# A language-model tower on one core: third norm transposed unsplit, VectorE's and ScalarE's attention lists reordered

## The chip, the cores and the metric

One core of one Trainium2 chip runs the whole program. The metric is device time in microseconds (us) of one execution. TensorE has two clock levels, 1.2 and 2.4 GHz; a granted clock of 1.00 in the profile is the upper one.

## The reference, cut to what matters

32 sequences of 128 tokens pass two layers with width 192. The changed stage is the attention of the second layer, with the addition of the first layer's expert outputs ahead of it and the norms on both sides:

```python
h = h + _L0_ffn_ref(_layernorm(h), ...)       # expert outputs, added at the stage's start
h = h + _L1_attn_ref(_layernorm(h), Wqk, Wvk) # third norm, then this:
    qe = einsum('bsd,hed->bhse', e_s, Wqk)    # "z": 16 heads, each 192 x 192
    scores = einsum('bqd,bhkd->bhqk', e_s, qe)
    ak = softmax(scores, axis=2)              # over the queries
    ws = einsum('bhqk,bkd->bhqd', ak, e_s)
    hk = einsum('bhqd,hod->bhqo', ws, Wvk)    # 12 columns per head
h = h + _L1_ffn_ref(_layernorm(h), ...)       # fourth norm
```

## The kernel before, in words

The function attend works in substeps. One substep n is one sequence and one half of the heads (8 of 16), so there are 64 of them; c is n modulo 8, and 8 substeps (4 sequences) are one turn of the loop. c = 0, 1 are the first half of the heads for two sequences, c = 2, 3 the second half for the same two, c = 4 to 7 the next two sequences. Substeps -6 to -1 are a lead, a few after 63 a tail. Each engine has its list, written out in the same loop; semaphores couple them. Matrix operands are split in a rounded high part and the rest, the low part, and products are summed from several matmuls.

TensorE's list in a substep: scores (L1115 to L1121, even heads to bank 0, odd heads to bank 1, five matmuls each), z for the pair's use two substeps on (L1131 to L1135, six groups of five), transposes of the third norm of a sequence (L1143, at c = 0, 1, 4, 5) or of the fourth norm (L1151, L1152), weighted values of the substep before (L1161), transposes back (L1171), router (L1176, L1178), value products (L1184 to L1188).

The z matmuls read the turned tokens (tokens_turned, in the code et) of two sequences together and wait for the semaphore t3_out, which counts sequences whose tokens are turned. The count that is asked for rises at c = 2 and at c = 6; the sequence that brings it is transposed at c = 1 or 5:

```python
wait(pe, t3_out, 4 * g + HG * (slot + half + 1))
```

ScalarE's list: exponentials of the even heads (L1204, four), z's third high part in two halves (L1216, L1217), exponentials of the odd heads, z's first and second high parts (both L1214), the copy of the turned tokens (L1222) or of the fourth norm's (L1228, L1229), the copy of the weighted values (L1233).

VectorE's list: maxima of even and odd scores (L1250), third norm (L1257, L1260), fourth norm (L1266), addition of an expert's output (L1272), low parts of z (third in L1284 and L1286, then reciprocals of the sums L1291, then first and second, L1280), statistics (L1295), values times reciprocals (L1302, semaphore vz_out), copy of values (L1312), addition to the tokens (L1319), router copy (L1322), statistics of the fourth norm (L1327), and their aggregation (L1332).

GpSimd does the norms' inverse roots (L1078, L1081), splits the third norm's rows in high and low (L1088, L1090) and issues the gathers of expert outputs (L1064). The bank of the third norm's transposes is bank 6.

Of the kernel before, what the change touches and what calls it, by code (L numbers as in the profile page):

```python
# [17 lines left out]
P = 128  # L18
SEQS, S, D = 32, 128, 192
TOK = SEQS * S  # L20
DA, DB = 128, D - 128
# [950 lines left out]
def attend(nc, k, A, ctx):  # L972
# [23 lines left out]
    e3, e3s = w.take(2, 2 * P), w.take(2, 2, 2 * P)  # L996
# [14 lines left out]
    split, t3_in, t3_out, vk_in, vk_out = (sem("d_" + n) for n in ("split", "t3_in", "t3_out", "vk_in", "vk_out"))  # L1011
# [23 lines left out]
    def on(n, lo=0, hi=N):  # L1035
        return not isinstance(n, int) or lo <= n < hi
# [15 lines left out]
    def seq_ahead(g, c, lag):  # L1052

        return seq_at(g, c - lag + 6)
# [5 lines left out]
    with nc.Block() as block:  # L1060
        @block.gpsimd
        def _(pool):
# [9 lines left out]
            for g, c in substeps(pool):  # L1072
# [10 lines left out]
                q, r = seq_ahead(g, c, 1)  # L1083
                if q is not None:
                    pool.wait_ge(ln3[4], q + 1)
                    wait(pool, t3_in, q - 1)
                    pool.sem_inc(k.paced)
# [14 lines left out]
        def _(pe):  # L1102
            pe.wait_ge(vz_set, 2)
            for g, c in substeps(pe):
# [86 lines left out]
        def _(act):  # L1191
            act.wait_ge(ones_set, 2)
            for g, c in substeps(act):
# [3 lines left out]
                for i in (0, 2, 1, 3, 4):  # L1197
# [39 lines left out]
        def _(dve):  # L1237
# [6 lines left out]
            for g, c in substeps(dve):  # L1244
                n, half, j = C * g + c, (c // HG) % 2, c % HG
                par = c % 2
                if on(n):
                    for odd in range(2):
                        dve.wait_ge(s_in[odd], n + 1)
                        dve.tensor_reduce(neg[:, par, HP * odd:HP * (odd + 1)],  # L1250
                                          bank[odd][:, :].rearrange("p (a b) -> p a b", a=HP),
                                          X, ALU.max, negate=True).then_inc(maxed[odd], 1)
                q, r = seq_ahead(g, c, 1)
                if q is not None:
                    dve.wait_ge(ln3[3], q + 1)
                    wait(dve, split, 2 * q - 2)
                    dve.tensor_scalar(e3[:, r % 2, 0:D], H[:, q, :], mv[:, 0, r, 0:1], rs[:, 0, r, :],  # L1257
                                      ALU.subtract, ALU.mult)

                    dve.tensor_scalar(e3[:, r % 2, D:2 * P], H[:, q, DA:D], mv[:, 0, r, 0:1], rs[:, 0, r, :],  # L1260
                                      ALU.subtract, ALU.mult).then_inc(ln3[4], 1)
                q, r = seq_behind(g, c, 3)
                if q is not None:
                    dve.wait_ge(ln4[3], q + 1)
                    wait(dve, t4_in, q - 1)
                    dve.tensor_scalar(e4[:, r % 2, :], H[:, q, :], mv[:, 1, r, 0:1], rs[:, 1, r, :],  # L1266
                                      ALU.subtract, ALU.mult).then_inc(ln4[4], 1)
                qa, ra = seq_ahead(g, c, 0)
                if qa is not None:
                    if isinstance(qa, int):  # L1270
                        dve.wait_ge(y_dma[y_part(qa)], y_all(y_part(qa)))
                    dve.scalar_tensor_tensor(H[:, qa, :], y[:, qa, :], k.pmax[:, qa_col(qa)], H[:, qa, :],  # L1272
                                             ALU.mult, ALU.add).then_inc(hy, 1)
                for i in (2, 0, 1):
                    if on(n, -HG, N - HG):
                        zz, two = z[1 - half], slice(2 * j, 2 * j + 2)
                        b = bank[2 + i][:, :].rearrange("p (a b) -> p a b", a=2)
                        if i < 2:
                            dve.wait_ge(high_out[i], n + HG + 1)
                            dve.tensor_tensor(zz[:, 1, i, two, :], b, zz[:, 0, i, two, :], ALU.subtract  # L1280
                                              ).then_inc(z_out[i], 1)
                        else:
                            dve.wait_ge(high_out[i], 2 * (n + HG + 1))
                            dve.tensor_tensor(zz[DB:P, 2, 0, two, :], b[0:DB], zz[0:DB, 2, 0, two, :],  # L1284
                                              ALU.subtract)
                            dve.tensor_tensor(zz[0:DB, 2, 1, two, :], b[DB:P], zz[DB:P, 2, 1, two, :],  # L1286
                                              ALU.subtract).then_inc(z_out[i], 1)
                    if i == 2 and on(n):
                        for odd in range(2):
                            dve.wait_ge(exped[odd], n + 1)  # L1290
                        dve.reciprocal(rec[:, par, :], sums[:, par, :]).then_inc(recip, 1)  # L1291
                if qa is not None:
                    dve.wait_ge(hy, qa + 1)
                    dve.sem_inc(k.paced)
                    dve.bn_stats(st[:, 0, ra, :], H[:, qa, :]).then_inc(ln3[0], 1)  # L1295
                if on(n):
# [4 lines left out]
                    v = vk[:, HG * (c // 4) + j, 96 * half:96 * half + 96]  # L1301
# [4 lines left out]

# [14 lines left out]
                if q is not None:  # L1321
                    dve.tensor_copy(k.rd[:, q, :], bank[5][:, 448:448 + RD]).then_inc(r_out, 1)  # L1322
                qb, rb = seq_behind(g, c, 2)
# [4 lines left out]
                for q, r, i, lns in ((qa, ra, 0, ln3), (qb, rb, 1, ln4)):  # L1328
                    if q is not None:
                        dve.wait_ge(lns[0], q + 1)  # L1330
                        dve.sem_inc(k.paced)
                        dve.bn_aggr(mv[:, i, r, :], st[:, i, r, :]).then_inc(lns[1], 1)  # L1332
# [296 lines left out]
```

## Time and profile before

| | us |
|---|---|
| runs before | 1090.54, 1093.13, 1096.42 (median 1093.13) |
| the profiled execution, own time | 1092.47 |
| its span, first to last instruction | 1090.6 |
| attention stage in the span, from the first to the last transposes of its norms | 448 to 954 |

The profile is of one execution. The own time is what the runs are measured by; the span lies inside it. Busy times of engines overlap, and matmuls are pipelined: the time from one matmul's start to the next one's start is what it costs, not its duration.

### The profile page before, as it was taken

What the parts mean: (1) busy time and instruction counts of PE and PEld (TensorE: products, weight loads), DVE (VectorE), ACT (ScalarE), POOL (GpSimd) and SP (SyncE); (2) the same over time, 40 slices, a digit from 0 to 9 for tenths busy, and PEclk for the clock granted to TensorE, in tenths of its full rate; (3) what the DMA queues carried; (4) which work ended last, traced back from release to release, by engine and by line L of the source; (5) the groups of instructions that cost most, each with busy time, mean ns of one, the idle gap of its engine ahead of it and who ended that gap; (6) DMA issues with size and microseconds to landing.
All of it is one profiled execution on the core that took longest, in us unless ns stands there. A gap on an engine that the chain in (4) does not pass through costs nothing. (4 is left out here: it accounts for less than half of the span.)

```text
span 1090.6 us, 24923 instructions
## 1 busy us (share of the span) xinstructions
PE 995.2 (91%) x7474; PEld 899.9 (83%) x7475; DVE 619.1 (57%) x1652; ACT 594.5 (55%) x2079; POOL 268.1 (25%) x487
## 2 busy tenths in 40 slices
PE   4989999448999999499999999999999999769998
PEld 3778988448999998488888888888888988549997
DVE  2434666613111111377777777777777776576675
ACT  1324444223434343277777777777777777565562
POOL 6522455617000000356321212122121211100000
PEclk9999999859999999699999999999999999879999
DMA  7459300171111110012000000000000000000001
GB/s 183 112 187 313 96 29 28 53 202 33 41 42 41 40 40 26 18 34 56 16 2 1 0 0 0 0 0 0 0 0 0 0 1 2 1 1 30 26 26 37
DMA packets 37373, 46.70 MB, mean 43 GB/s; under 512 B 5220, under 2 KB 33086, under 8 KB 36546
## 3 DMA queue, kind: packets, MB, share of 16 engines
q1 hardware_dynamic: 24722, 30.76, 9.4%
q0 software_dynamic: 4608, 9.44, 3.2%
q10 hardware_dynamic: 7984, 5.76, 1.7%
q8 instruction: 30, 0.49, 0.2%
q14 instruction: 29, 0.24, 0.1%
HBM read 28.11 MB, written 14.75 MB: 39 GB/s over the span
## 5 line engine op out<-in xcount | busy, mean ns | idle before, releaser
L1204 ACT ACTIVATE wz_a<-bank,attend_free 128x128 f32<-128x128 f32 x512 | 181.4, 367 | 121.7 <-DVE attend_free L1250 120.1
L1131 PE MATMUL bank<-tokens_turned,wz_high_and_b 128*128 128x256 f32 x384 | 108.2, 282 | 0.7 <-ACT tokens_turned L1222 0.7
L1133 PE MATMUL bank<-tokens_turned,wz_low 128*128 128x256 f32 x384 | 108.8, 283 | 0.0
L1132 PE MATMUL bank<-tokens_turned,wz_high_and_b 128*128 128x256 f32 x384 | 108.2, 282 | 0.0
L1134 PE MATMUL bank<-tokens_turned,wz_high_and_b 128*128 128x256 f32 x384 | 108.1, 281 | 0.0
L1135 PE MATMUL bank<-tokens_turned,wz_high_and_b 128*128 128x256 f32 x384 | 107.4, 280 | 0.0
L1204 ACT ACTIVATION_READ_ACCUMULATOR wz_a<-bank,attend_free 128x1 f32 x512 | 104.3, 204 | 0.0
L937 ACT ACTIVATE turned<-bank 128x384 f32<-128x384 f32 x78 | 37.4, 491 | 119.9 <-PE bank L908 119.9
L907 PE MATMUL bank<-turned 128*128 128x128 f32 x468 | 94.8, 285 | 4.6 <-issue 2.7
L1078 POOL TENSOR_TENSOR attend_free<-attend_free,keep 128x1 f32<-128x1 f32 x64 | 12.1, 190 | 350.0 <-DVE attend_free L1332 350.0
L1284 DVE TENSOR_TENSOR z<-bank,z 64x512 fp32r<-64x512 f32 x64 | 43.8, 684 | 90.7 <-ACT z L1217 90.7
L908 PE MATMUL bank<-turned 65*128 65x128 f32 x468 | 94.4, 284 | 0.0
L1280 DVE TENSOR_TENSOR z<-bank,z 128x512 fp32r<-128x512 f32 x128 | 82.6, 686 | 13.5 <-ACT z L1214 13.3
L963 DVE COPY turned<-wide 128x768 f32 x39 | 28.1, 721 | 100.5 <-PE bank L908 96.0
L1250 DVE TENSOR_REDUCE attend_free<-bank 128x4 f32<-128x512 f32 x128 | 83.1, 675 | 2.6 <-PE bank L1121 1.3
L922 PE MATMUL bank<-wide,turned 128*128 x468 | 82.9, 327 | 0.8 <-DVE turned L969 0.8
L907 PEld LDWEIGHTS bank<-turned 128*128 128x128 f32 x468 | 75.5, 200 | 6.3 <-issue 3.3
L922 PEld LDWEIGHTS bank<-wide,turned 128*128 128x128 f32 x468 | 75.4, 191 | 1.1 <-issue 1.1
L1131 PEld LDWEIGHTS bank<-tokens_turned,wz_high_and_b 128*128 128x128 f32 x384 | 72.8, 190 | 3.6 <-ACT tokens_turned L1222 1.1
L1064 POOL DMA_INDIRECT turned<-sorted_y,keep x32 | 30.8, 963 | 180.7 <-SPq L1060 172.0
L1132 PEld LDWEIGHTS bank<-tokens_turned,wz_high_and_b 128*128 128x128 f32 x384 | 72.8, 190 | 2.6
L908 PEld LDWEIGHTS bank<-turned 65*128 65x128 f32 x468 | 74.7, 200 | 0.0
(306 smaller groups left out, 2816.5 us busy)
## 6 DMA issues: line engine op xcount, KB each, us to landing
wide<-in_w_e SPq DMA_DIRECT2D x4, 1152.0 KB
sorted_x<-wide SPq DMA_DIRECT2D x1, 3744.0 KB, 12.4
turned<-sorted_x SPq DMA_DIRECT2D x39, 96.0 KB, 1.9
sorted_y<-turned ACTq DMA_DIRECT2D x39, 96.0 KB, 1.6
wide<-in_w_e SPq DMA_DIRECT2D x4, 768.0 KB
out<-forward_free SPq DMA_DIRECT2D x32, 96.0 KB, 1.6
keep<-rows SPq DMA_DIRECT2D x16, 189.0 KB
wz_a<-in_wz SPq DMA_DIRECT2D x1, 1632.0 KB, 7.4
```

The costliest lines, as they stand in the source:

```text
L907: pe.matmul(o, w1a[:, m], xt[:, r, 0, :], start=True, stop=False)
L908: mm = pe.matmul(o, w1b[0:DB1, m], xt[0:DB1, r, 1, :], start=False, stop=True)
L922: mm = pe.matmul(bank[4][:, 0:D], ht[:, r, c, :], k.w2e[:, e, c, :], start=(c == 0), stop=(c == FC - 1))
L1131: pe.matmul(o, wz[:, 0, m], src[:, AH, :], start=True, stop=False)
L1132: pe.matmul(o, wz[:, 0, m], src[:, AL, :], start=False, stop=False)
L1133: pe.matmul(o, wz_low[:, m], src[:, AH, :], start=False, stop=False)
L1134: pe.matmul(o, wz[:, 1, m], src[:, BH, :], start=False, stop=False)
L1135: mm = pe.matmul(o, wz[:, 1, m], src[:, BL, :], start=False, stop=True)
L1204: ins = act.activation(probs[:, par, a, :], bank[i][:, S * p:S * (p + 1)], ACT.Exp, bias=neg[:, par, a:a + 1], accum_out=sums[:, par, a:a ...
L1250: dve.tensor_reduce(neg[:, par, HP * odd:HP * (odd + 1)], bank[odd][:, :].rearrange("p (a b) -> p a b", a=HP), X, ALU.max, negate=True).th ...
L1280: dve.tensor_tensor(zz[:, 1, i, two, :], b, zz[:, 0, i, two, :], ALU.subtract).then_inc(z_out[i], 1)
L1284: dve.tensor_tensor(zz[DB:P, 2, 0, two, :], b[0:DB], zz[0:DB, 2, 0, two, :], ALU.subtract)
```

## The change: what it does

Four things are rewritten in attend.

The third norm's rows are no longer split by GpSimd ahead of the transposes. TensorE transposes the unsplit rows (two transposes for four); ScalarE casts the high part out of the bank (new semaphore t3_high); VectorE subtracts it from the bank to give the low part, and this now signals t3_out.

VectorE's list is turned round: what stood at a substep's end (from values times reciprocals to the aggregations) is a function close, called in the next substep right behind the two maxima. The subtraction for the turned tokens is in close, behind the values times reciprocals. The third and fourth norms move behind the reciprocals.

ScalarE casts z's first high part ahead of the odd exponentials.

In the lead substeps, statistics and aggregation of the third norm follow the addition at once, and close stands at the substep's own end.

```diff
-                    pool.tensor_copy(e3s[:, r % 2, 0, :].bitcast(F32R), e3[:, r % 2, :]).then_inc(split, 1)
-                    pool.wait_ge(split, 2 * q + 1)
-                    pool.tensor_tensor(e3s[:, r % 2, 1, :], e3[:, r % 2, :], e3s[:, r % 2, 0, :], ALU.subtract
-                                       ).then_inc(split, 1)
...
-                    pe.wait_ge(split, 2 * q + 2)
+                    pe.wait_ge(ln3[4], q + 1)
                     wait(pe, t3_out, q)
...
-                    for i in range(4):
-                        mm = pe.transpose(bank[6][:, S * i:S * (i + 1)],
-                                          e3s[:, r % 2, i // 2, P * (i % 2):P * (i % 2) + P], k.ident)
+                    for i in range(2):
+                        mm = pe.transpose(bank[6][:, S * i:S * (i + 1)], e3[:, r % 2, P * i:P * (i + 1)], k.ident)
...
-                for i in (0, 2, 1, 3, 4):
+                for i in (0, 2, 3, 1, 4):
...
-                    act.copy(et[:, r // HG, :, S * j:S * (j + 1)],
-                             bank[6][:, :].rearrange("p (a b) -> p a b", a=4)).then_inc(t3_out, 1)
+                    act.copy(et[:, r // HG, AH:BH + 1, S * j:S * (j + 1)],
+                             bank[6][:, 0:2 * S].rearrange("p (a b) -> p a b", a=2)).then_inc(t3_high, 1)
...
+            def add_expert(q):
+
+                if isinstance(q, int):
+                    dve.wait_ge(y_dma[y_part(q)], y_all(y_part(q)))
+                dve.scalar_tensor_tensor(H[:, q, :], y[:, q, :], k.pmax[:, qa_col(q)], H[:, q, :],
+                                         ALU.mult, ALU.add).then_inc(hy, 1)
+
+            def statistics(q, r):
+
+                dve.wait_ge(hy, q + 1)
+                dve.sem_inc(k.paced)
+                dve.bn_stats(st[:, 0, r, :], H[:, q, :]).then_inc(ln3[0], 1)
...
+            def close(g, c, lead):
...
+                q, r = seq_ahead(g, c, 2)
+                if q is not None:
+                    dve.wait_ge(t3_high, q + 1)
+                    cols = slice(S * j, S * (j + 1))
+                    dve.tensor_tensor(et[:, r // HG, AL:BL + 1, cols],
+                                      bank[6][:, 0:2 * S].rearrange("p (a b) -> p a b", a=2),
+                                      et[:, r // HG, AH:BH + 1, cols], ALU.subtract).then_inc(t3_out, 1)
...
+                if not lead and not (isinstance(n, int) and n == 0):
+                    close(g, c - 1, False)
+                qa, ra = seq_ahead(g, c, 0)
+                if qa is not None:
+                    add_expert(qa)
+                    if lead:
+                        statistics(qa, ra)
+                        spread(qa, ra, 0, ln3)
+                if on(n, -HG, N - HG):
+                    low_part(2, n, half, j)
+                if on(n):
+                    for odd in range(2):
+                        dve.wait_ge(exped[odd], n + 1)
+                    dve.reciprocal(rec[:, par, :], sums[:, par, :]).then_inc(recip, 1)
...
+                if on(n, -HG, N - HG):
+                    low_part(0, n, half, j)
+                    low_part(1, n, half, j)
+                if lead:
+                    close(g, c, True)
```

VectorE's list in the loop, at the place where substep 1 ends and substep 2 begins, before the change (attend_free holds norms, maxima and sums, keep the tokens, bank the eight banks):

```order
661 L1280 TENSOR_TENSOR z<-bank,z 128x512 [waits z_high_out0]
662 L1280 TENSOR_TENSOR z<-bank,z 128x512 [waits z_high_out1]
663 L1302 TENSOR_TENSOR attend_free<-wz_a,attend_free 128x8x12 [waits d_pv_in,d_vk_out,d_recip]
664 L1319 ISA [waits d_r_in,d_vk_in,d_back_in]
665 L1319 TENSOR_TENSOR keep<-keep,bank 128x2x4x12
666 L1327 ISA [waits d_added]
667 L1327 BN_STATS attend_free<-keep 128x6
668 L1332 BN_AGGR attend_free<-attend_free 128x2 [waits d4_stats]
669 L1250 TENSOR_REDUCE attend_free<-bank 128x4 [waits d_s_in0]
670 L1250 TENSOR_REDUCE attend_free<-bank 128x4 [waits d_s_in1]
671 L1266 TENSOR_SCALAR attend_free<-keep,attend_free 128x192 [waits d_t4_in,d4_rstd]
```

The same place after the change, where L1325 is the maxima, L1263 the values times reciprocals, L1271 the new subtraction and L1309 z's first and second low parts:

```order
668 L1341 RECIPROCAL attend_free<-attend_free 128x8 [waits d_exped1,d_exped0]
669 L1355 TENSOR_SCALAR attend_free<-keep,attend_free 128x192 [waits d_t4_in,d4_rstd]
670 L1309 TENSOR_TENSOR z<-bank,z 128x512 [waits z_high_out0]
671 L1309 TENSOR_TENSOR z<-bank,z 128x512 [waits z_high_out1]
672 L1325 TENSOR_REDUCE attend_free<-bank 128x4 [waits d_s_in0]
673 L1325 TENSOR_REDUCE attend_free<-bank 128x4 [waits d_s_in1]
674 L1263 TENSOR_TENSOR attend_free<-wz_a,attend_free 128x8x12 [waits d_pv_in,d_vk_out,d_recip]
675 L1271 TENSOR_TENSOR tokens_turned<-bank,tokens_turned 128x2x128 [waits d_t3_high]
676 L1286 ISA [waits d_r_in,d_vk_in,d_back_in]
677 L1286 TENSOR_TENSOR keep<-keep,bank 128x2x4x12
678 L1297 BN_STATS attend_free<-keep 128x6 [waits d_added]
679 L1251 BN_AGGR attend_free<-attend_free 128x2 [waits d4_stats]
```

The maxima have moved ahead of the multiplication, the addition and the statistics, and the new subtraction stands third behind the maxima's start.

TensorE's list after the change, where a substep's scores of the odd heads end and its z matmuls begin (L1122; the first of them carries the wait for t3_out, as L1131 did before):

```order
1985 L1106 MATMUL bank<-z,tokens_turned 128x512 [waits z_high_out1,d_exped1]
1986 L1107 MATMUL bank<-z,tokens_turned 128x512
1987 L1109 MATMUL bank<-z,tokens_turned 128x512 [waits z_out2]
1988 L1110 MATMUL bank<-z,tokens_turned 128x512
1989 L1112 MATMUL bank<-z,tokens_turned 128x512 [waits z_out1]
1990 L1122 MATMUL bank<-tokens_turned,wz_high_and_b 128x256 [waits z_out2,d_t3_out]
1991 L1123 MATMUL bank<-tokens_turned,wz_high_and_b 128x256
```

Nothing has moved in this piece; what has moved is the engine that signals d_t3_out.

## Rows read from the trace of the kernel before

**Rows 1.** The page, busy us, share of the span and instructions of each engine.

```profile
PE 995.2 (91%) x7474; PEld 899.9 (83%) x7475; DVE 619.1 (57%) x1652; ACT 594.5 (55%) x2079; POOL 268.1 (25%) x487
```

**Rows 2.** Windows, the attention loop: us, busy of PE, PEld, DVE, ACT, POOL, clock.

```profile
540.00:926.00 386.00, 385.99 (x3316) 344.39 (x3318) 288.15 (x700) 287.75 (x1143) 75.92 (x198) 1.00 0.00 0
```

**Rows 3.** Timeline of the head: start, us, engine, line, operation, idle before and releaser.

```profile
444.50 0.38 DVE L1257 TENSOR_SCALAR attend_free<-keep,attend_free 128x192 f32<-128x192 f32 x1 [0.96 <-POOL attend_free L1081]
...
448.48 1.08 PE L1143 MATMUL bank<-keep,attend_free 128*128 128x128 f32 x4 [13.68 <-POOL attend_free L1090]
...
452.14 0.58 PE L1131 MATMUL bank<-tokens_turned,wz_high_and_b 128*128 128x256 f32 x1 [0.68 <-ACT tokens_turned L1222]
```

**Rows 4.** Timeline, TensorE: a substep without transposes of the third norm, one with.

```profile
490.67 0.28 PE L1135 MATMUL bank<-tokens_turned,wz_high_and_b 128*128 128x256 f32 x1
490.88 0.64 PE L1161 MATMUL bank<-wz_a,attend_free 128*32 128x128 f32 x16
...
719.78 0.28 PE L1135 MATMUL bank<-tokens_turned,wz_high_and_b 128*128 128x256 f32 x1
719.90 0.60 PE L1143 MATMUL bank<-keep,attend_free 128*128 128x128 f32 x4
720.43 0.64 PE L1161 MATMUL bank<-wz_a,attend_free 128*32 128x128 f32 x16
```

**Rows 5.** Timeline, substep 2: end of the scores on TensorE, maxima on VectorE.

```profile
479.73 0.39 PE L1121 MATMUL bank<-z,tokens_turned 128*128 128x512 f32 x1
...
479.96 0.28 PE L1131 MATMUL bank<-tokens_turned,wz_high_and_b 128*128 128x256 f32 x1
...
480.16 0.69 DVE L1250 TENSOR_REDUCE attend_free<-bank 128x4 f32<-128x512 f32 x1 [0.40 <-PE bank L1121]
...
480.77 0.41 DVE L1272 SCALAR_TENSOR_TENSOR keep<-turned,keep 128x192 f32<-128x192 f32 x1
```

**Rows 6.** Timeline, VectorE: values times reciprocals and the operation behind it.

```profile
714.76 0.25 DVE L1302 TENSOR_TENSOR attend_free<-wz_a,attend_free 128x96 f32<-128x96 f32 x1
...
714.93 0.25 DVE L1319 TENSOR_TENSOR keep<-keep,bank 128x96 f32 x1
```

**Rows 7.** Groups by line, VectorE, whole attention stage: busy us, mean ns, idle before.

```profile
L1280 DVE TENSOR_TENSOR z<-bank,z 128x512 fp32r<-128x512 f32 x128 | 82.6, 686 | 13.5 <-ACT z L1214 13.3
...
L1319 DVE TENSOR_TENSOR keep<-keep,bank 128x96 f32 (+1 forms) x64 | 15.8, 247 | 2.4 <-PE bank L1178 2.4
```

**Rows 8.** Timeline, a score matmul of substep 0 released by VectorE.

```profile
462.90 0.69 DVE L1286 TENSOR_TENSOR z<-bank,z 64x512 fp32r<-64x512 f32 x1
...
463.65 0.50 PE L1118 MATMUL bank<-z,tokens_turned 128*128 128x512 f32 x1 [0.16 <-DVE z L1286]
...
463.99 0.40 PE L1119 MATMUL bank<-z,tokens_turned 128*128 128x512 f32 x1
```

**Rows 9.** Timeline, one substep with c = 1 or 5 and the start of the next.

```profile
713.98 0.48 PE L1115 MATMUL bank<-z,tokens_turned 128*128 128x512 f32 x1
...
716.02 1.29 DVE L1250 TENSOR_REDUCE attend_free<-bank 128x4 f32<-128x512 f32 x2
...
720.74 1.09 ACT L1214 CAST z<-bank 128x512 fp32r<-128x512 f32 x2
...
720.96 0.20 DVE L1291 RECIPROCAL attend_free<-attend_free 128x8 f32<-128x8 f32 x1 [0.21 <-ACT wz_a L1204]
721.37 1.29 DVE L1280 TENSOR_TENSOR z<-bank,z 128x512 fp32r<-128x512 f32 x2 [0.20 <-ACT z L1214]
721.39 0.50 PE L1115 MATMUL bank<-z,tokens_turned 128*128 128x512 f32 x1
...
722.42 0.39 PE L1121 MATMUL bank<-z,tokens_turned 128*128 128x512 f32 x1
```

**Rows 10.** Windows: the tail, then a gap of TensorE and the stretch behind it.

```profile
938.40:942.00 3.60, 2.60 (x11) 1.85 (x11) 1.40 (x6) 2.93 (x17) 0.64 (x2) 1.00 0.00 0
971.60:975.00 3.40, 0.00 (x0) 0.00 (x0) 3.14 (x5) 2.36 (x5) 0.00 (x0) 1.00 0.00 0
976.30:979.70 3.40, 3.40 (x9) 2.62 (x8) 1.71 (x4) 2.28 (x4) 0.00 (x0) 0.51 0.00 0
```

More of the change, by code:

```diff
@@ L995, in attend @@
     ot = w.take(2, 2, P)
-    e3, e3s = w.take(2, 2 * P), w.take(2, 2, 2 * P)
+    e3 = w.take(2, 2 * P)
     e4, e4t = w.take(2, D), w.take(2, 2, S)
@@ L1010, in attend @@
     ln4 = [sem("d4_" + n) for n in ("stats", "aggr", "eps", "rstd", "normed")]
-    split, t3_in, t3_out, vk_in, vk_out = (sem("d_" + n) for n in ("split", "t3_in", "t3_out", "vk_in", "vk_out"))
+    t3_in, t3_high, t3_out, vk_in, vk_out = (sem("d_" + n) for n in ("t3_in", "t3_high", "t3_out", "vk_in", "vk_out"))
     z_in = [sem(f"z_in{c}") for c in range(3)]
@@ L1245, in _, with spread @@
+            def spread(q, r, i, lns):
+                dve.wait_ge(lns[0], q + 1)
+                dve.sem_inc(k.paced)
+                dve.bn_aggr(mv[:, i, r, :], st[:, i, r, :]).then_inc(lns[1], 1)
+            def close(g, c, lead):
                 n, half, j = C * g + c, (c // HG) % 2, c % HG
                 par = c % 2
[L1247 to L1295, printed above, removed]
                 if on(n):
@@ L1300, in _ @@
                     wait(dve, pv_in, n - 1)
-                    v = vk[:, HG * (c // 4) + j, 96 * half:96 * half + 96]
+                    v = vk[:, HG * ((c // 4) % 2) + j, 96 * half:96 * half + 96]
                     dve.tensor_tensor(vz[:, par, :, 0:HO].rearrange("p (a b) o -> p a b o", a=2),
@@ L1322, in _ @@
                     dve.tensor_copy(k.rd[:, q, :], bank[5][:, 448:448 + RD]).then_inc(r_out, 1)
+                qa, ra = seq_ahead(g, c, 0)
+                if qa is not None and not lead:
+                    statistics(qa, ra)
                 qb, rb = seq_behind(g, c, 2)
@@ L1327, in _ @@
                     dve.bn_stats(st[:, 1, rb, :], H[:, qb, :]).then_inc(ln4[0], 1)
[L1328 to L1332, printed above, removed]
+                if qa is not None and not lead:
+                    spread(qa, ra, 0, ln3)
+                if qb is not None:
+                    spread(qb, rb, 1, ln4)
@@ new lines, in _ @@
+            for g, c in substeps(dve):
+                n, half, j = C * g + c, (c // HG) % 2, c % HG
+                par = c % 2
+                lead = isinstance(n, int) and n < 0
+                if on(n):
+                    for odd in range(2):
+                        dve.wait_ge(s_in[odd], n + 1)
+                        dve.tensor_reduce(neg[:, par, HP * odd:HP * (odd + 1)],
+                                          bank[odd][:, :].rearrange("p (a b) -> p a b", a=HP),
+                                          X, ALU.max, negate=True).then_inc(maxed[odd], 1)
+                if not lead and not (isinstance(n, int) and n == 0):
+                    close(g, c - 1, False)
+                qa, ra = seq_ahead(g, c, 0)
+                if qa is not None:
+                    add_expert(qa)
+                    if lead:
+                        statistics(qa, ra)
+                        spread(qa, ra, 0, ln3)
+                if on(n, -HG, N - HG):
+                    low_part(2, n, half, j)
+                if on(n):
+                    for odd in range(2):
+                        dve.wait_ge(exped[odd], n + 1)
+                    dve.reciprocal(rec[:, par, :], sums[:, par, :]).then_inc(recip, 1)
+                q, r = seq_ahead(g, c, 1)
+                if q is not None:
+                    dve.wait_ge(ln3[3], q + 1)
+                    wait(dve, t3_in, q - 1)
+                    dve.tensor_scalar(e3[:, r % 2, 0:D], H[:, q, :], mv[:, 0, r, 0:1], rs[:, 0, r, :],
+                                      ALU.subtract, ALU.mult)
+                    dve.tensor_scalar(e3[:, r % 2, D:2 * P], H[:, q, DA:D], mv[:, 0, r, 0:1], rs[:, 0, r, :],
+                                      ALU.subtract, ALU.mult).then_inc(ln3[4], 1)
+                q, r = seq_behind(g, c, 3)
+                if q is not None:
+                    dve.wait_ge(ln4[3], q + 1)
+                    wait(dve, t4_in, q - 1)
+                    dve.tensor_scalar(e4[:, r % 2, :], H[:, q, :], mv[:, 1, r, 0:1], rs[:, 1, r, :],
+                                      ALU.subtract, ALU.mult).then_inc(ln4[4], 1)
+                if on(n, -HG, N - HG):
[3 more added lines that the diff above has]
+                    close(g, c, True)
```

19 lines of the change are left out of this document (13 added, 6 removed).

## The prediction, made before the changed kernel ran

> **What bounds the kernel now.** I read the page's busy shares first: TensorE is at 91% of the span, VectorE and ScalarE at 57% and 55% [rows 1]. A share over the whole span says little of one stage, so I then asked for the attention loop alone, in windows: over 386 us TensorE is busy for 385.99 us at a granted clock of 1.00 [rows 2]. The view of waits has no row for TensorE in that stretch. So the rule for this loop is simple. A microsecond of VectorE or ScalarE that is saved or moved is worth nothing, a matmul removed is worth its spacing, and any wait put into TensorE's queue is paid in full. The question about the change is therefore not how much it saves on VectorE but what TensorE now waits for. Ahead of the loop lies a short stage that is bound otherwise: the first transposes of TensorE wait 13.68 us for GpSimd's subtraction, and the first z matmul comes 3.66 us after them [rows 3].
>
> The own time of the profiled execution is 1092.47 us, 0.06% under the median of 1093.13, and I make the sum against it. Half a per cent, 5.5 us, is what a measurement of this kernel can tell from no change.
>
> **Transposes, 4 to 2 per sequence.** Of one sequence two transposes go. In a substep with them, the weighted-values matmul (L1161) starts 0.65 us after the last z matmul; in one without any, 0.21 us after it [rows 4]. Four cost 0.44 us, two 0.22. Two of the 32 sequences belong to the head; 30 x 0.22 = 6.6 us less. GpSimd's two split instructions go too, and ScalarE's copy is half as wide; both are off the path in the loop, so nothing is booked.
>
> A rule weighed against this: the Trainium skill, "TensorE: Matmul & The Clock Gate", Part 4, gives about 275 ns for one transpose in a kernel's context. By that, 60 transposes fewer would give an estimated 16.5 us and a time of about 1101. The spacing in [rows 4] is 0.11 us each, so the measurement decides against it.
>
> **The wait that the change adds.** Before, ScalarE alone finished the turned tokens: one copy wrote high and low parts and signalled t3_out. Now ScalarE writes the high part (t3_high), and VectorE subtracts and signals t3_out. That subtraction stands in close(), and close(c - 1) now stands behind both maxima of substep c. The second maximum waits for the last score matmul of substep c. TensorE's z matmuls, which follow these score matmuls directly, wait at c = 2 and c = 6 for t3_out of the sequence that was transposed one substep earlier. So twice in eight substeps TensorE must finish its scores, then stand still while VectorE does the rest of its list up to the subtraction; behind that wait are queued all 30 z matmuls, the transposes and the weighted values. Before, the signal had come earlier.
>
> Its price, from a substep where VectorE was in time. The last score matmul starts at 479.73, the first z matmul at 479.96. VectorE's second maximum starts at 480.16 and the next instruction at 480.77 [rows 5]: 1.04 us after the last score matmul the multiplication by the reciprocals can start. The next instruction behind such a multiplication starts 0.17 us later [rows 6]. The new subtraction is not in the trace. Its nearest rows are VectorE's tensor-tensor operations with one side in PSUM: 0.247 us for 96 columns, 0.686 for 512 [rows 7]. A line through them gives 0.42 us for 256, which I take; the bounds are the two ends. VectorE's end to TensorE's start takes 0.06 us, and the matmul behind a released one comes 0.34 us after it instead of about 0.23 [rows 8], 0.1 lost. So TensorE goes on 1.04 + 0.17 + 0.42 + 0.06 = 1.69 us after the last score matmul instead of 0.23, and with 0.1 the stall is 1.56 us. z matmuls run in substeps 0 to 61, so the places are 2, 6, ... 58: 15 of them, 23.4 us. With 0.25 or 0.69 us for the subtraction it is 1.39 or 1.83 each, 20.9 or 27.5 us. Nothing covers this: TensorE's queue is in order and the loop has no other work ahead of the wait.
>
> **A second, smaller wait, at the start of substeps 2 and 6.** The last score matmul of the even heads needs the low part of z from VectorE's previous substep. Before, this low part started at 721.37, took 0.69, and TensorE asked at 722.42: 0.36 us to spare [rows 9]. The change moves this three ways. (a) The first maximum: before at 2.04 us after the substep's first score matmul (713.98, 716.02). Now it could be as early as 1.03 + 0.43 = 1.46, but VectorE is then still at the low parts of substep 0, which come late for the same reasons; I take 1.85, so 0.2 earlier. (b) ScalarE does a cast of z, 0.6 us (half of the pair in [rows 9] and a little), ahead of the odd exponentials, so the reciprocal comes 0.6 later. (c) Between reciprocal and low part now stands a normalization of about 0.3 us instead of a wait of 0.2: 0.1 later. The low part is 0.5 later, and TensorE asks 0.22 sooner since two transposes are gone. 0.36 - 0.5 - 0.22 is about -0.35: a stall of 0.35 x 15 = 5.2 us. With the maximum at 1.46 it is nothing; with it at 2.04 it is 0.55, so 8.3. I take 0.35, because both low parts of substep 0 also stand behind its normalization. At the other odd substeps the rest of the queue (values, transposes of the fourth norm) gives room enough, and I book nothing.
>
> **The head.** Before, the first z matmul came at 452.14, after 1.08 us of four transposes each and ScalarE copies for two sequences, and the first transposes waited for GpSimd, which did the second sequence's power before the first sequence's split [rows 3]. Now the first norm, which was released at 444.50, is followed directly by two transposes: they can start 0.7 us later, near 445.2, which is 3.2 us sooner than 448.48. Two transposes for four save half of 1.08 us per sequence; VectorE's subtraction adds 0.42, and the copy gets a bit shorter. In the lead the second sequence's add and statistics also move ahead of the first's norm. I take -3.6 us; if the second sequence's norm then sets the pace -1.5, if all of it comes through -5.
>
> **Sum.** -6.6 + 23.4 + 5.2 - 3.6 = +18.4, so 1092.5 + 18.4 = **1111 us**. By the bounds: 20.9 + 0 - 6.6 - 5 = +9.3 (1102) to 27.5 + 8.3 - 6.6 - 1.5 = +27.7 (1120).
>
> **Rivals.**
> 1. Not slower: the stall is not there. The one mechanism: VectorE reaches the subtraction before TensorE asks, so that only the savings count, -6.6 - 3.6, with 1082. It decides at (6.6 + 3.6) / 15 = 0.68 us per place; under that the kernel is not slower. For it speaks only that VectorE has idle time. Against it: the second maximum can't begin before the last score matmul ends, and with its 0.61 us alone it is past 0.68 when the release is counted. A stall between 0.3 and 1.0 would be no change. Chance of both 0.09: faster 0.04, same 0.05.
> 2. VectorE becomes the bound more widely. It gets 0.42 us in every second substep, norms move behind the reciprocal, and the statistics that GpSimd waits for come half a substep later, which also delays the gathers at the start. If 0.8 us more is lost at each of the 15 places, +12: 1123. For it: VectorE's list of one substep is about three quarters of the time already (288 of 386 us, [rows 2]). Against: after each stall VectorE gets 1.5 us to catch up. Chance 0.12.
> 3. The clock falls at each stall. After a gap of 3.40 us in which TensorE did nothing, the next 3.40 us ran at a granted 0.51, the lower level of 1.2 GHz; a stretch with a gap of about 1 us ran at 1.00 throughout [rows 10]. At 0.51 for 3.4 us about 1.7 us are lost, 15 times 25 us: 1136. A stall of 1.6 us lies between the two, nearer to the short one, with 2.3 us of dense scores ahead of it. Chance 0.05. The Trainium skill, "TensorE: Matmul & The Clock Gate", Part 1, says that the half rate is the default which activity lifts; the rows agree, and by that rule this stall would do harm only if it let the clock fall.
>
> **How the numbers follow.** Main case 0.74, 1102 to 1120, and its middle is the forecast. To leave out no more than 2 in 10 I reach to rival 2 above and a little below the bounds: 1098 to 1124. Faster by over 0.5% 0.04, within 0.5% 0.05, slower 0.91.
>
> **What would show it.** Right: in the new loop TensorE has 15 or 16 idle stretches of about 1.5 us ahead of the first z matmul of a substep (L1122 there), released by VectorE's subtraction (L1271), about 30 us apart, at an unchanged clock; two transposes per sequence; the first z matmul of the head near 448.5. The second wait would be idle time of 0.2 to 0.5 us ahead of L1112, released by a low part of z (L1309). Wrong: no idle time at L1122, or a share of TensorE still at 100% in the loop; a granted clock under 1.00 there; idle time ahead of other matmuls of the same total, which would be rival 2.

## The result, and the profile after

The changed kernel takes 1115.36 us, the median of 4 runs (1112.60 to 1117.13), against 1093.40 us of the kernel before (4 runs, 1090.54 to 1096.42): a ratio of 1.022, 95% interval 1.019 to 1.025. The prediction was 1111 us. The profiled execution took 1117.13 us, span 1115.0 us; before it was 1092.47 and 1090.6.

The page first: busy us, share of the span and instructions of each engine, to hold against [rows 1].

```profile
PE 997.9 (89%) x7410; PEld 893.0 (80%) x7411; DVE 636.2 (57%) x1684; ACT 592.6 (53%) x2079; POOL 232.8 (21%) x423
```

TensorE has 64 instructions fewer (the transposes), VectorE 32 more (the subtractions), GpSimd 64 fewer (the split). The shares hardly move; the loss can't be read from them. The window of [rows 2] shows it (us, busy of PE, PEld, DVE, ACT, POOL, granted clock):

```profile
540.00:926.00 386.00, 367.41 (x3108) 320.45 (x3107) 289.84 (x703) 274.70 (x1090) 48.20 (x146) 1.00 0.00 0
```

TensorE stood still for 18.59 of 386 us, at an unchanged clock of 1.00. The view of waits names the two places (engine and line that wait, who releases, us in total, times, longest):

```profile
PE bank L1122 <- DVE tokens_turned L1271: 20.2, 16, 1.3
...
PE bank L1112 <- DVE z L1309: 5.5, 18, 1.2
```

L1122 is the first z matmul, L1271 the new subtraction; L1112 is the score matmul with z's low part, L1309 that low part. In the timeline of one such substep (c = 6; start, us, engine, line, operation, idle before and releaser) both stand within three microseconds; the first two rows belong to the substep ahead of it:

```profile
632.49 0.48 PE L1106 MATMUL bank<-z,tokens_turned 128*128 128x512 f32 x1
...
634.07 0.68 DVE L1325 TENSOR_REDUCE attend_free<-bank 128x4 f32<-128x512 f32 x1
...
638.26 0.28 PE L1126 MATMUL bank<-tokens_turned,wz_high_and_b 128*128 128x256 f32 x1
638.38 0.38 PE L1134 MATMUL bank<-keep,attend_free 128*128 128x128 f32 x2
638.69 0.65 PE L1151 MATMUL bank<-wz_a,attend_free 128*32 128x128 f32 x16
...
639.54 0.20 DVE L1341 RECIPROCAL attend_free<-attend_free 128x8 f32<-128x8 f32 x1 [0.70 <-ACT wz_a L1194]
640.07 1.29 DVE L1309 TENSOR_TENSOR z<-bank,z 128x512 fp32r<-128x512 f32 x2
640.24 0.40 PE L1110 MATMUL bank<-z,tokens_turned 128*128 128x512 f32 x1
640.81 0.50 PE L1112 MATMUL bank<-z,tokens_turned 128*128 128x512 f32 x1 [0.18 <-DVE z L1309]
641.15 0.39 PE L1106 MATMUL bank<-z,tokens_turned 128*128 128x512 f32 x1
...
642.08 0.40 PE L1112 MATMUL bank<-z,tokens_turned 128*128 128x512 f32 x1
642.51 0.69 DVE L1325 TENSOR_REDUCE attend_free<-bank 128x4 f32<-128x512 f32 x1 [0.47 <-PE bank L1112]
643.28 0.42 DVE L1271 TENSOR_TENSOR tokens_turned<-bank,tokens_turned 128x256 fp32r<-128x256 f32 x1
643.76 0.39 PE L1122 MATMUL bank<-tokens_turned,wz_high_and_b 128*128 128x256 f32 x1 [1.28 <-DVE tokens_turned L1271]
```

The last score matmul starts at 642.08, VectorE's second maximum behind it at 642.51, the subtraction at 643.28, and only then, at 643.76, the z matmuls go on: 1.68 us later, where [rows 5] has 0.23. At 640.81 a score matmul comes 0.57 us after the one ahead of it, and the next 0.34 later, where two spacings of 0.23 would do: 0.45 lost.

Four substeps repeat. From the first score matmul of a substep to that of the fourth substep behind it, counted for every substep between 590 and 910 us, they take 30.50 us before (the median; 30.41 to 30.64) and 31.96 after (31.90 to 31.97). Fifteen times 1.46 is 21.9 us. That this equals the difference of the two medians is partly chance: from substep 2 to substep 62 it is 457.13 us before and 482.07 after, 24.94 more, as the first of the fifteen places lose more than the later ones, and the head gives some of it back.

Three rows for the head, to hold against [rows 3]: the first transposes, the second sequence's, and the first z matmul.

```profile
448.65 0.66 PE L1134 MATMUL bank<-keep,attend_free 128*128 128x128 f32 x2 [10.63 <-DVE attend_free L1349]
450.38 0.66 PE L1134 MATMUL bank<-keep,attend_free 128*128 128x128 f32 x2 [1.07 <-DVE tokens_turned L1271]
451.96 0.58 PE L1122 MATMUL bank<-tokens_turned,wz_high_and_b 128*128 128x256 f32 x1 [0.92 <-DVE tokens_turned L1271]
```

The z matmul comes 0.18 us sooner in the span than before, but the stage ahead of it, whose code is the same in both, ended 3.23 us later in this execution. The last matmuls of the experts, before:

```profile
432.58 2.21 PE L922 MATMUL bank<-wide,turned 128*128 x12 [0.78 <-DVE turned L969]
```

and after:

```profile
435.81 2.21 PE L922 MATMUL bank<-wide,turned 128*128 x12 [0.78 <-DVE turned L969]
```

From their end to the first z matmul it was 17.35 us and is 13.94: the head gained 3.41.

### The profile page after: what moved, and what is told of

Same layout as the page of the kernel before. It is cut to its first block and busy times, and to the rows that moved or that the text cites. A ratio compares the mean times of both kernels' runs of the same rounds, so it can differ in the third digit from the quotient of the medians.

```text
span 1115.0 us, 24687 instructions
## 1 busy us (share of the span) xinstructions
PE 997.9 (89%) x7410; PEld 893.0 (80%) x7411; DVE 636.2 (57%) x1684; ACT 592.6 (53%) x2079; POOL 232.8 (21%) x423
## 5 line engine op out<-in xcount | busy, mean ns | idle before, releaser
L1122 PE MATMUL bank<-tokens_turned,wz_high_and_b 128*128 128x256 f32 x384 | 110.2, 287 | 20.2 <-DVE tokens_turned L1271 20.2
L1123 PE MATMUL bank<-tokens_turned,wz_high_and_b 128*128 128x256 f32 x384 | 108.4, 282 | 0.0
L1325 DVE TENSOR_REDUCE attend_free<-bank 128x4 f32<-128x512 f32 x128 | 87.9, 689 | 35.2 <-PE bank L1112 30.5
L1194 ACT ACTIVATION_READ_ACCUMULATOR wz_a<-bank,attend_free 128x1 f32 x512 | 106.7, 208 | 0.0
L1122 PEld LDWEIGHTS bank<-tokens_turned,wz_high_and_b 128*128 128x128 f32 x384 | 72.9, 190 | 28.9 <-DVE tokens_turned L1271 27.1
L1309 DVE TENSOR_TENSOR z<-bank,z 128x512 fp32r<-128x512 f32 x128 | 82.5, 686 | 3.2 <-ACT z L1204 1.1
L1204 ACT CAST z<-bank 128x512 fp32r<-128x512 f32 x128 | 76.3, 596 | 4.3 <-PE bank L1126 2.7
L1123 PEld LDWEIGHTS bank<-tokens_turned,wz_high_and_b 128*128 128x128 f32 x384 | 73.2, 191 | 1.9
L1125 PEld LDWEIGHTS bank<-tokens_turned,wz_high_and_b 128*128 128x128 f32 x384 | 73.2, 191 | 0.0
```

What stands on the lines that cost most here:

```text
L1122: pe.matmul(o, wz[:, 0, m], src[:, AH, :], start=True, stop=False)
L1123: pe.matmul(o, wz[:, 0, m], src[:, AL, :], start=False, stop=False)
L1125: pe.matmul(o, wz[:, 1, m], src[:, BH, :], start=False, stop=False)
L1194: ins = act.activation(probs[:, par, a, :], bank[i][:, S * p:S * (p + 1)], ACT.Exp, bias=neg[:, par, a:a + 1], accum_out=sums[:, par, a:a ...
L1204: act.copy(zz[:, 0, i, two, :], b).then_inc(high_out[i], 1)
L1325: dve.tensor_reduce(neg[:, par, HP * odd:HP * (odd + 1)], bank[odd][:, :].rearrange("p (a b) -> p a b", a=HP), X, ALU.max, negate=True).th ...
```

## The experiments

Ten kernels, each compared with the kernel before on the same chip; as the chips differ, the ratios compare better than the times. The kernel before had medians of 1092.51 (e1 to e4), 1090.98 (e5, e6, e7, e9) and 1090.71 us (e8, e10). The table gives the ratio with its 95% interval, and the median of four substeps counted as above, in one trace each. None leaves out a part of the computation; e2 does one subtraction twice.

| kernel | us | ratio to before | four substeps, us |
|---|---|---|---|
| before | | | 30.50 |
| the change | 1115.36 | 1.022 (1.019 to 1.025) | 31.96 |
| e1_low_ahead | 1093.51 | 1.002 (1.000 to 1.003) | 30.69 |
| e2_low_twice | 1118.83 | 1.024 (1.022 to 1.026) | 32.28 |
| e3_cast_late | 1105.08 | 1.012 (1.010 to 1.014) | 31.53 |
| e4_close_end | 1125.87 | 1.030 (1.028 to 1.032) | 33.34 |
| e5_gather_ahead | 1110.02 | 1.017 (1.014 to 1.020) | 31.96 |
| e6_cast_alone | 1110.67 | 1.017 (1.014 to 1.020) | 31.74 |
| e7_close_end_cast_late | 1109.05 | 1.015 (1.012 to 1.018) | 32.16 |
| e8_low_ahead_gather_ahead | 1090.26 | 1.000 (0.998 to 1.001) | 30.67 |
| e9_low_ahead_cast_late | 1078.98 | 0.989 (0.986 to 0.991) | 29.95 |
| e10_maxima_first_alone | 1110.89 | 1.020 (1.017 to 1.022) | 32.01 |

**e1_low_ahead.** In the changed kernel the subtraction alone moves from behind the next substep's maxima to ahead of them; the new function tokens_low holds its wait and the subtraction.

```diff
-                q, r = seq_ahead(g, c, 2)
-                if q is not None:
-                    dve.wait_ge(t3_high, q + 1)
...
+                if not lead and not (isinstance(n, int) and n == 0):
+                    tokens_low(g, c - 1)
                 if on(n):
                     for odd in range(2):
...
```

> The changed kernel (1115.4 us) with one move: VectorE subtracts for the turned tokens ahead of the two maxima instead of behind them. Theory (TensorE's queue pays for the late t3_out): the 15 or 16 idle times of 1.28 us ahead of L1122 go, 15 x 1.56 = 23.4 us; the first maximum comes about 0.35 later at c = 1 and 5, so the second wait (a score matmul on z's low part) grows from 0.45 to about 0.8, 5 us back. About 1097 us, between 1090 and 1100. Rival (VectorE's list has become too long, wherever the subtraction stands): its list is no shorter, so 1108 to 1118.

It took 1093.51 us. In its timeline at c = 2 the subtraction (L1260 here) stands ahead of the maxima, and the z matmuls follow the scores 0.23 us on, without a wait:

```profile
666.64 0.50 PE L1112 MATMUL bank<-z,tokens_turned 128*128 128x512 f32 x1 [0.44 <-DVE z L1315]
667.10 0.42 DVE L1260 TENSOR_TENSOR tokens_turned<-bank,tokens_turned 128x256 fp32r<-128x256 f32 x1
667.43 0.68 DVE L1333 TENSOR_REDUCE attend_free<-bank 128x4 f32<-128x512 f32 x1
...
667.93 0.40 PE L1112 MATMUL bank<-z,tokens_turned 128*128 128x512 f32 x1
668.16 0.28 PE L1122 MATMUL bank<-tokens_turned,wz_high_and_b 128*128 128x256 f32 x1
```

So the larger term is the place of one subtraction in VectorE's list. The second wait is left, and it has grown from 0.18 to 0.44 us.

**e2_low_twice.** The subtraction is done twice, the first time into a scratch.

```diff
+                    dve.tensor_tensor(again[:, r, :, :], bank[6][:, 0:2 * S].rearrange("p (a b) -> p a b", a=2),
+                                      et[:, r // HG, AH:BH + 1, cols], ALU.subtract)
```

> The changed kernel with the subtraction done twice, the first time into a scratch tile; only extra work is added. Theory: the signal t3_out comes one subtraction later, 0.34 to 0.42 us per place, so the idle time ahead of L1122 grows from 1.28 to about 1.65 and the time by 15 x 0.34 to 0.42 = 5 to 6.5 us: about 1121. Rival (VectorE's load bounds the loop): the subtraction is in every second substep, 32 times 0.42 = 13 us: about 1128.

1118.83 us, 3.5 more than the change, where 5 to 6.5 were expected. The waits between 540 and 925 us are 1.6 instead of 1.3 us (L1123 is the first z matmul here, L1274 the second subtraction):

```profile
PE bank L1123 <- DVE tokens_turned L1274: 19.4, 12, 1.6
```

Four substeps grow by 0.32 us, 4.8 us in 15 places and about what the second subtraction adds from start to start: what VectorE does ahead of the signal is paid in full at this place.

**e3_cast_late.** The change with ScalarE's old order of casts.

```diff
-                for i in (0, 2, 3, 1, 4):
+                for i in (0, 2, 1, 3, 4):
```

> The changed kernel with ScalarE's old order: z's first high part cast behind the odd exponentials. Theory: the wait ahead of L1112 at c = 2 and 6 (0.34 idle, 0.45 with the restart) came from the cast that delays the reciprocal by 0.6, so it goes: 15 x 0.45 = 6.8 us, about 1108.6; the wait ahead of L1122 stays at 1.28. Rival (the wait comes from the norms that now stand between reciprocal and low part, the cast is hidden): the low part waits for its cast instead, no change, 1115.

1105.08 us, 10.3 under the change, where 6.8 was expected. Four substeps give 0.43, 6.5 us in 15 places, as expected; from the first substep's first score matmul to the last substep's it is 492.65 us against 500.56, so 7.9. What is beyond lies outside this stretch. Executions differ there without an edit: in e3's trace the first score matmul starts at 456.12 us, in the change's at 462.88, and the work up to it is the same. The wait at L1112 has gone; the other has not changed.

**e4_close_end.** VectorE's old order in the loop (norms behind the maxima, closing work at the end of its own substep, the subtraction in it), with the unsplit rows, the early cast and the new head kept.

```diff
-                if not lead and not (isinstance(n, int) and n == 0):
-                    close(g, c - 1, False)
+                if not lead:
+                    norms(g, c)
...
-                if lead:
-                    close(g, c, True)
+                close(g, c, lead)
```

> The changed kernel with VectorE's old order in the loop (norms behind the maxima, close at the end of its own substep, the subtraction in it); unsplit rows, ScalarE's early cast and the new lead stay. Theory: t3_out comes about 0.6 us before TensorE asks, the wait ahead of L1122 is gone, the transposes' 6.6 and the head's 3.4 us stay saved, the early cast costs up to 0.3 us per place: 1093.4 - 10 + 0 to 5 = 1083 to 1089. Rival (the subtraction on VectorE itself is what the loop can't hold): 1105 or more.

1125.87 us, the slowest of all: the expectation, 1083 to 1089 us, failed outright. The subtraction is in time here (the waits have no row for L1122), and yet everything is late:

```profile
639.89 0.20 DVE L1359 RECIPROCAL attend_free<-attend_free 128x8 f32<-128x8 f32 x1 [0.69 <-ACT wz_a L1194]
640.12 1.29 DVE L1309 TENSOR_TENSOR z<-bank,z 128x512 fp32r<-128x512 f32 x2
640.87 0.50 PE L1112 MATMUL bank<-z,tokens_turned 128*128 128x512 f32 x1 [0.89 <-DVE z L1309]
...
642.82 1.26 DVE L1343 TENSOR_REDUCE attend_free<-bank 128x4 f32<-128x512 f32 x2
...
643.51 0.37 ACT L1194 ACTIVATE wz_a<-bank,attend_free 128x128 f32<-128x128 f32 x1 [2.71 <-DVE attend_free L1343]
```

The maxima at 642.82 did not wait for scores; they came when VectorE got to them. Scores done, VectorE still had its reciprocal (late, behind exponentials that now stand behind the early cast), low parts and closing work to do; the exponentials waited for the maxima, and the next reciprocal for those. That is a loop of VectorE and ScalarE: between 540 and 925 us VectorE's maxima waited for scores once. It led to the next two kernels.

**e6_cast_alone.** The kernel before with the early cast as its only edit, in the form of e3's diff reversed.

> The kernel before with ScalarE's early cast alone (high parts in the order 0, 2, 3, 1, 4). Theory: the loop of VectorE and ScalarE (7.45 to 7.55 us a substep) grows by about 0.3 us and passes TensorE's 7.63 us: some 0.15 us more in each of 60 substeps, 1092.5 + 10 = 1102 us (1097 to 1112). Rival: the early cast only moves a wait of ScalarE and is harmless to the old order: 1092.5 us (1090 to 1095).

1110.67 us: the theory's side, with about twice the loss in a substep that was expected. Waits of VectorE and ScalarE between 540 and 925 us in the kernel before,

```profile
DVE attend_free L1291 <- ACT wz_a L1204: 10.7, 50, 0.2
DVE z L1280 <- ACT z L1214: 10.2, 50, 0.2
...
DVE attend_free L1250 <- PE bank L1121: 0.7, 2, 0.4
```

```profile
ACT wz_a L1204 <- DVE attend_free L1250: 96.2, 51, 2.0
```

and in e6 waits of VectorE and of TensorE:

```profile
DVE attend_free L1291 <- ACT wz_a L1204: 34.1, 49, 0.7
```

```profile
PE bank L1121 <- DVE z L1280: 10.1, 13, 1.1
```

The reciprocal waits 0.70 instead of 0.21 us, and the 0.20 us wait for the cast behind it has gone: 0.29 us more in a substep. Four substeps grew by 1.24 us, 0.31 a substep on the average; TensorE pays it mostly at one place in four substeps, the score matmul L1121 that waits for z's low part. The rows of before say why nothing absorbs it: VectorE's maxima (L1250) waited for scores (L1121) twice in 51 substeps, and ScalarE's exponentials (L1204) waited for the maxima in every one. TensorE was full, but VectorE and ScalarE between them had nothing to spare either.

**e7_close_end_cast_late.** e4 with e3's edit, and with GpSimd's gathers asked for ahead of its wait (the diff of e5).

> The kernel of e4_close_end with ScalarE's old order of casts, and GpSimd asking for the expert rows ahead of its wait for the statistics. Theory: e4 was slow because VectorE and ScalarE form a loop (maxima, exponentials, reciprocal, low parts, closing work, next maxima) that in the kernel before takes 7.45 to 7.55 us a substep beside TensorE's 7.63, and the early cast puts the reciprocal some 0.5 us later in it (0.3 us net, since the low part then waits no longer for its cast). With the old order the loop holds only the new subtraction more, 0.34 us in two substeps of four, 0.17 us a substep: about the time of the kernel before less the head's 3.4 us, 1088 to 1096 us. Rival: what slows e4 is the closing work at the substep's end by itself, with the subtraction in it; then this stays at 1112 us or more.

1109.05 us, between the two. 16.8 us of e4's loss go with the cast and the gathers, but 18 against the kernel before stay. I had counted the subtraction alone in the loop and had taken the loop as shorter than TensorE's time, which e6 denies. The new closing work also has its statistics and their aggregate back to back: from z's last low part to the maxima, in a substep with new values, it takes 1.20 us here (642.16 to 643.36) against 0.94 (669.28 to 670.22 before). And three of the stalls that the loop's slips make are followed by a lower clock. One is TensorE's wait at 665.14, shown with windows ahead of it, around it and behind it:

```profile
665.14 0.50 PE L1106 MATMUL bank<-z,tokens_turned 128*128 128x512 f32 x1 [1.77 <-ACT z L1204]
```

```profile
650.00:662.90 12.90, 12.90 (x118) 11.57 (x116) 8.57 (x24) 7.94 (x32) 1.96 (x6) 1.00 0.00 0
662.90:665.10 2.20, 0.47 (x6) 0.20 (x2) 1.58 (x3) 2.17 (x11) 0.00 (x0) 1.00 0.00 0
665.10:669.00 3.90, 3.86 (x10) 3.05 (x11) 3.07 (x8) 1.43 (x6) 0.74 (x2) 0.59 0.00 0
```

How the 18 us divide between these was not tried. The last section shows that a stall's length alone does not settle whether the clock falls.

**e10_maxima_first_alone.** The kernel before with VectorE's new order alone: the rows split on GpSimd, four transposes, the old casts, no subtraction. Its edit is the part of the change from close() to the loop, without the subtraction.

> The kernel before with VectorE's new order alone (maxima at the head of a substep, the last substep's closing work behind them): the third norm's rows are split on GpSimd as before, there is no subtraction, and ScalarE casts in the old order. Theory: in the kernel before the loop of VectorE and ScalarE and TensorE's own work are nearly even (30.51 us measured for four substeps; TensorE's own work is 29.95 in e9_low_ahead_cast_late, whose transposes are 0.44 fewer, so 30.39); maxima first takes the closing work off the loop and gives 0.12 us in four substeps, 2 us in all, less about 2.5 us lost once at the start to late rows: 1091 us (1087 to 1095), the same as the kernel before. Rival: the new order is itself the cause of the slowness (norms late, GpSimd's split and the transposes later still): 1100 us or more.

1110.89 us: the rival. TensorE's transposes wait for GpSimd at two substeps in four:

```profile
656.25 0.19 POOL L1078 TENSOR_TENSOR attend_free<-attend_free,keep 128x1 f32<-128x1 f32 x1 [6.76 <-DVE attend_free L1261]
...
657.50 0.72 POOL L1090 TENSOR_TENSOR attend_free<-attend_free 128x256 f32<-128x256 f32 x1
...
658.36 0.65 PE L1143 MATMUL bank<-keep,attend_free 128*128 128x128 f32 x4 [0.68 <-POOL attend_free L1090]
```

VectorE's aggregate, which GpSimd waited for 6.76 us, comes behind the maxima now, and GpSimd's power, cast and subtraction stand between it and the transposes. So no part of the change that was put into the old kernel is harmless there: the early cast costs 20 us, the maxima first cost 20 us while the split stays on GpSimd, and the unsplit rows in e7, with the new head and the moved gathers beside them, 18.

**e5_gather_ahead.** The change with GpSimd asking for the experts' rows ahead of its wait for statistics.

```diff
+                while isinstance(n, int) and asked < SEQS and asked < 4 * (n + 2):
+                    gather(asked)
+                    asked += 1
...
-                while isinstance(n, int) and asked < SEQS and asked < 4 * (n + 2):
-                    gather(asked)
-                    asked += 1
```

> The changed kernel with GpSimd asking for the expert rows ahead of its wait for the statistics, as its only edit. Theory: the 3.05 us that VectorE waits once for rows at 530.81 us of the changed kernel's trace come from the gathers standing half a substep later behind that wait; asked for first, some 2.6 us are saved once: 1112.8 us (1110 to 1115). Rival: the rows come late for another reason (the memory's time itself), and nothing changes: 1115.4 us.

1110.02 us. From the first substep's scores to the last substep's it takes 498.07 us against the change's 500.56, 2.49 less, and VectorE's wait for the rows, in the change

```profile
530.81 1.29 DVE L1325 TENSOR_REDUCE attend_free<-bank 128x4 f32<-128x512 f32 x2 [3.05 <-DMA turned<-sorted_y,keep]
```

is not in its trace. The ratio is 0.5% lower, about 5 us; the other half is not explained, and the two intervals overlap. In e8, which is e1 with the gathers moved, the ratio falls by 0.2%, and those intervals overlap too.

**e8 and e9.** e9_low_ahead_cast_late joins e1, e3 and e5; e8_low_ahead_gather_ahead is e9 with the early cast put back.

> The kernel of e1_low_ahead with ScalarE's old order of casts, and GpSimd asking for the expert rows ahead of its wait. Theory: what is left of the stall in e1 is the second wait, for z's low part (8.37 us in one substep of four), of which the old order gave back 0.44 us in e3; 15 times that is 6.6 us, and the gathers give some 2.6 us once: 1084 us (1080 to 1088), faster than the kernel before (1092.5 us) by 0.5 to 1.1%. Rival: e3's gain beyond its trace was chance and the early cast costs nothing once the subtraction is ahead: 1091 us.

> The kernel e9_low_ahead_cast_late with the change's early cast put back, so that it is e1_low_ahead with only the gathers moved. Theory: TensorE's work of 29.95 us in four substeps is lengthened to the 30.68 us of e1 by the wait for z's low part alone: 15 times 0.73 is 11 us above e9, 1090 us (1087 to 1093). Rival: the early cast cost little and the moved gathers did most of it: 1080 to 1084 us.

e8 took 1090.26 us, as expected, and e9 1078.98, under the 1080 to 1088 that were expected: the cast costs 11.3 us in this place (15 times 0.72 in the table is 10.8) where 6.6 were counted, and e9 is 1.1% faster than the kernel before. In e9 TensorE is full again and VectorE now waits for scores, 78 times (the window and VectorE's waits from 540 to 925 us):

```profile
540.00:925.00 385.00, 384.91 (x3325) 343.61 (x3324) 304.44 (x735) 292.56 (x1158) 50.17 (x152) 1.00 0.00 0
```

```profile
DVE attend_free L1333 <- PE bank L1112: 39.7, 78, 1.2
```

29.95 us is thus TensorE's own work in four substeps. With the two transposes a sequence that the kernel before does more (0.44) it would be 30.39; its 30.50 was 0.11 over that. The change's 31.96 is 29.95 + 1.56 for the subtraction + 0.45 for z's low part.

## Why the prediction was right, point by point

- **Transposes, -6.6.** Right. From the last z matmul to the weighted values it is 0.43 us (638.26 to 638.69), before 0.65 [rows 4].
- **The wait for the subtraction, +23.4.** Right in place, count and size: 1.68 us after the last score matmul where 1.69 was worked out, the subtraction's mean 417 ns where the line through [rows 7] gave 0.42; the first row of the waits has 15 such places and one in the head. e1 takes it away, e2 lengthens it.
- **The second wait, +5.2.** Right in place and cause, a little small: 0.45 us for 0.35, so 6.8 us. The reciprocal's wait of 0.70 for the odd exponentials is the early cast of step (b); e3 takes it away. That the size came out so near is luck. The first maximum starts 1.58 us after the substep's first score matmul (632.49 to 634.07) where step (a) took 1.85, so the low part is 0.19 later and not 0.5; and TensorE would ask at 640.47 (0.23 after 640.24), so 0.46 sooner than in [rows 9] and not 0.22: 7.98 us after that first score matmul, where it was 8.44. The two errors nearly cancel.
- **The head, -3.6.** 3.41 from the experts' end, nearly all of it ahead of the first transposes, as worked out. The first z matmul stands at 451.96 and not near 448.5, as the stage ahead ended later.
- **Not booked:** the experts' rows that come late once. Rival 2 named the delay, the sum had nothing for it; e5 gives 2.5 us.
- **Missed in the reading:** "A microsecond of VectorE or ScalarE that is saved or moved is worth nothing." e6 moves one cast and pays 20 us. TensorE at 385.99 of 386 us did bound the loop, but so, within 0.11 us in four substeps, did the loop of VectorE and ScalarE. The sum survived since the change takes the closing work out of that loop as it puts the cast in. The same reading made e4 and e7 fail. In the trace of the change VectorE waits for scores 60 times between 540 and 925 us, so there this loop has room again:

```profile
DVE attend_free L1325 <- PE bank L1112: 24.0, 60, 0.5
```

- **Rival 1** decided at 0.68 us a place; it was 1.56. **Rival 3:** in the profiled execution the clock stayed at 1.00 through all 15 stalls. The prediction gave it little chance by the length of the stall; e4 and e7, in the last section, show that length does not decide, so this part came out right without its reason being shown.

The sum with the measured terms is -6.6 + 23.3 + 6.8 - 3.4 + 2.5 less 1.7 (15 times the 0.11), so 20.9 us. The attention stage, from the experts' end to the router's last matmul, grew by 19.83 in the two traces (956.32 - 434.79 and 979.38 - 438.02, their difference); the stretch behind the last substep's first score matmul got 0.95 shorter, for which the sum has no term. The other 4.6 us by which the spans differ lie in stages with the same code.

The Trainium skill, "TensorE: Matmul & The Clock Gate", Part 4, has about 275 ns for a transpose in a kernel's context. As a duration the trace agrees: four transposes 0.11 us apart end 0.60 us after the first one starts [rows 4], so one lasts about 0.27. As the price of one in a dense row it does not: two fewer gave 0.22 us.

## What to carry to other kernels

An engine that is busy 100% of the time does not prove that the others have room: look whether the first instruction of their lists ever waits for it. Here VectorE's did so twice in 51 substeps, and a second bound ran at the same pace. In an in-order list, put what another engine waits for ahead of the instruction that itself waits for that engine's newest result. A helper engine's work that is harmless under one order (GpSimd's split) can become the bound under another, so parts of a change are priced together and then taken out one at a time.

## What the runs showed of the hardware

The length of a stall alone does not decide whether TensorE's clock falls. In the change fifteen stalls of 1.28 us, about 32 us apart and with dense matmuls between, left the granted clock at 1.00, and so did 14 of the 15 stalls of 1.61 us in e2's loop. In e7, of five stalls of 1.77 to 1.83 us three were followed by 4 us at a mean granted clock of 0.57 to 0.65, with scores every 0.43 instead of 0.23 us, so the lower level of 1.2 GHz for most of it. The other two were followed by 4 us at 1.00. In e4 there are 14 stalls of 0.88 or 0.89 us ahead of the same line (L1112) between 460 and 925 us; two were followed by 4 us at 0.57, the others by 1.00. Windows behind two stalls of e4, at 573.85 and 640.87, and one of e7:

```profile
573.85:577.85 4.00, 4.00 (x15) 3.44 (x16) 3.46 (x10) 1.36 (x8) 0.74 (x2) 0.57 0.00 0
640.87:644.87 4.00, 4.00 (x28) 3.74 (x29) 3.53 (x10) 1.36 (x8) 0.74 (x2) 1.00 0.00 0
```

```profile
793.82:797.82 4.00, 4.00 (x24) 3.58 (x25) 3.63 (x10) 1.53 (x6) 0.74 (x2) 1.00 0.00 0
```

The late expert rows make another such pair. They cost TensorE a stall of 1.17 us in the change, at 544.93, with the clock at 1.00 behind it (e5, without the late rows, has no such stall). The same stall at 541.90 in e2 was followed by 9.5 us at the lower level, in which the remaining stall of 1.61 us lies:

```profile
542.50:552.00 9.50, 7.88 (x32) 6.88 (x32) 4.71 (x11) 3.79 (x15) 0.79 (x2) 0.50 0.00 0
```

In e1 one of 1.18 us was followed by 4 us at 0.57. So the price of such a stall differs from place to place and from trace to trace; what decides was not tried.
